# Two steps' values products into one bank, copied out together

### What does this kernel compute?

```python
q, k, v = heads(x @ Wq + bq), heads(x @ Wk + bk), heads(x @ Wv + bv)   # k, v repeated 4 times
scores = einsum('bhqd,bhkd->bhqk', q, k) / sqrt(16) + causal_mask
attn = softmax(scores)
out = einsum('bhqk,bhkd->bhqd', attn, v) @ Wo + bo
x = layernorm(x + out)
inter = silu(x/128 @ w_gate.T) * (x/128 @ w_up.T)
inter_q = trunc(clip(inter * 128, -128, 127))
down = inter_q @ w_down.T
x = layernorm(x + trunc(clip(down * 128, -128, 127)))
```

### What does the change do?

The values product of two steps is made at once, in the odd steps, into the two halves of bank 6; ScalarE copies the whole bank, 512 columns, once for two steps. The tile of probabilities has four slots in place of three. The maxima rows have one buffer in place of two, so their split waits for the transfer of the four steps before. The triangle later_keys is stored once, 128 wide, and read by the products as a broadcast. The rows of ones, of zeros and of maxima share one tile, and the sources of two transfers lose their brackets (left out below).

```diff
@@ -41,7 +41,7 @@
     UH = UNIT * REP
     QKV = D + 2 * KV * HD
     LAG2, LAGV = 6, 8
-    PROBS = 3
+    PROBS = 4
     SCALE = float(HD) ** -0.5
     PAIRED = (I_TILES - 1) // 2
     assert REP == 4 and C == 4 and QKV == 768 and N == 1024 and I_TILES % 2
...
@@ -122,10 +122,10 @@
         KB = 1024
         identity = keep("identity", [P, P], F32)
         identity_bf = keep("identity_bf", [P, P], BF16)
-        later_keys = keep("later_keys", [P, REP, P], BF16)
-        ones32 = keep("ones32", [32, T], F32)
-        zeros32 = keep("zeros32", [32, T], F32)
-        max_rows = keep("max_rows", [UH, 2, 2, T], F32R)
+        later_keys = keep("later_keys", [P, P], BF16)
+
+        rows = keep("rows", [P, 2, T], F32)
+        ones32, zeros32, max_rows = rows[32:64, 0, :], rows[64:96, 0, :], rows[0:UH].bitcast(F32R)
         neg_max = keep("neg_max", [P, 2, 2, UH], F32)
         b_cols = keep("b_cols", [P, 6], F32)
         sums = keep("sums", [P, 2, 32], F32)
...
@@ -152,7 +152,7 @@
         r_oc = region(4 * KB)
         r_q = region(32 * KB)
         r_k1 = region(32 * KB)
-        r_p = region(18 * KB)
+        r_p = region(24 * KB)
         KT = [tile("KT", [P, 2, KV, HALF], F32R, r) for r in (r_k0, r_k1)]
         QT = tile("QT", [P, H // 2, HALF], F32R, r_q)
         v_ones = tile("v_ones", [P, TT * KV, HD, 2], F32, r_v)
...
@@ -349,12 +349,12 @@
                 for r in range(2):
                     row = 3 + 32 * r
                     sp.dma_start(QT[row:row + W4 + 1:W4, pairs, :].bitcast(F32),
-                                 max_rows[:, u % 2, r, :].bitcast(F32)).then_inc(max_in[u % 2], 16)
+                                 max_rows[:, r, :].bitcast(F32)).then_inc(max_in[u % 2], 16)
 
             def outputs(group):
 
                 ch, gi = group // 2, group % 2
-                sp.wait_ge(o_out, 2 * group + 2)
+                sp.wait_ge(o_out, group + 1)
                 if ch >= 2:
                     sp.wait_ge(o_lo_done, ch - 1)
                 rows = slice(W4 * gi, W4 * gi + W4)
...
@@ -440,18 +440,20 @@
         @block.gpsimd
         def _(pool):
             nc.gpsimd.memset(zeros[:, :], 0.0).then_inc(zeros_set, 1)
-            nc.gpsimd.memset(ones32[:, :], 1.0).then_inc(const_rows, 1)
-            nc.gpsimd.memset(zeros32[:, :], 0.0).then_inc(const_rows, 1)
+            pool.wait_ge(zeros_set, 1)
+            nc.gpsimd.memset(ones32, 1.0).then_inc(const_rows, 1)
+            nc.gpsimd.memset(zeros32, 0.0).then_inc(const_rows, 1)
+            pool.wait_ge(const_rows, 2)
             nc.gpsimd.memset(KT[0][:, :, :, :].bitcast(F32), 0.0).then_inc(kt_zero, 1)
             nc.gpsimd.memset(identity[:, :], 0.0).then_inc(zeroed, 1)
             nc.gpsimd.memset(identity_bf[:, :], 0.0).then_inc(zeroed, 1)
-            nc.gpsimd.memset(later_keys[:, :, :], 0.0).then_inc(zeroed, 1)
+            nc.gpsimd.memset(later_keys[:, :], 0.0).then_inc(zeroed, 1)
             pool.wait_ge(zeroed, 3)
             for m in (identity, identity_bf):
                 nc.gpsimd.affine_select(out=m[:, :], in_=m[:, :], compare_op=ALU.not_equal, fill=1.0, base=0,
                                         pattern=[[-1, P]], channel_multiplier=1).then_inc(consts, 1)
-            nc.gpsimd.affine_select(out=later_keys[:, :, :], in_=later_keys[:, :, :], compare_op=ALU.is_ge, fill=MASKED,
-                                    base=0, pattern=[[0, REP], [-1, P]], channel_multiplier=1).then_inc(consts, 1)
+            nc.gpsimd.affine_select(out=later_keys[:, :], in_=later_keys[:, :], compare_op=ALU.is_ge, fill=MASKED,
+                                    base=0, pattern=[[-1, P]], channel_multiplier=1).then_inc(consts, 1)
             nc.gpsimd.memset(eps_col[:, :], LN_EPS).then_inc(consts, 1)
             nc.gpsimd.memset(v_ones[:, :, :, 1], 1.0).then_inc(consts, 1)
             nc.gpsimd.memset(QT[:, 4:H // 2, :].bitcast(F32), 0.0).then_inc(qt_zero_pool, 1)
...
@@ -589,7 +591,8 @@
                 keys_and_queries(s)
                 if s:
                     pe.wait_ge(max0, s)
-                mm(bank[0][:, :], identity_bf[:, :], later_keys[:, :, :].rearrange("p h k -> p (h k)"), True, False, True)
+                mm(bank[0][:, :].rearrange("p (h k) -> p h k", h=REP), identity_bf[:, :],
+                   later_keys[:, :].unsqueeze(1).to_broadcast([P, REP, P]), True, False, True)
                 for c in range(2):
                     last = mm(bank[0][:, c * T:(c + 1) * T], QT[:, pairs_of(s) + c, keys], KT[half][:, :, g, keys], False, c == 1, True)
                 last.then_inc(s0_done, 1)
...
@@ -602,7 +605,7 @@
                     mm(bank[1 + c][:, :], QT[:, pairs_of(s) + c, b * T + P:b * T + T], KT[half][:, :, g, b * T:b * T + T],
                        True, False, True)
                     mm(bank[1 + c][:, :].rearrange("p (h k) -> p h k", h=2)[:, :, P:T], identity_bf[:, :],
-                       later_keys[:, 0:2, :], False, True, True).then_inc(s1_done, 1)
+                       later_keys[:, :].unsqueeze(1).to_broadcast([P, 2, P]), False, True, True).then_inc(s1_done, 1)
 
             def transpose_maxima(u):
                 pe.wait_ge(*reader[0])
...
@@ -630,19 +633,22 @@
                 last.then_inc(st_done, 1)
 
             def pv(s):
-                half, g, b = at(s)
-                pe.wait_ge(masked, s + 1)
+
+                half, g, _ = at(s)
                 if s:
-                    pe.wait_ge(o_out, s)
+                    pe.wait_ge(o_out, s // 2)
                 if s % HSTEPS == 0:
                     pe.wait_ge(v_in, half + 1)
-                row = (4 * half + 2 * b) * KV + g
-                for j in range(REP):
-                    mm(bank[6][32 * j:32 * j + 32, 0:T], v_ones[:, row, :, :].rearrange("p d two -> p (d two)"),
-                       probs[:, s % PROBS, 0:3:2, j, :], True, False, True)
-                for j in range(REP):
-                    last = mm(bank[6][32 * j:32 * j + 32, P:T], v_ones[:, row + KV, :, :].rearrange("p d two -> p (d two)"),
-                              probs[:, s % PROBS, 1, j, :], False, True, True)
+                for b in range(2):
+                    row = (4 * half + 2 * b) * KV + g
+                    pe.wait_ge(masked, s + b + 1)
+                    for j in range(REP):
+                        mm(bank[6][32 * j:32 * j + 32, b * T:b * T + T], v_ones[:, row, :, :].rearrange("p d two -> p (d two)"),
+                           probs[:, (s + b) % PROBS, 0:3:2, j, :], True, False, True)
+                    for j in range(REP):
+                        last = mm(bank[6][32 * j:32 * j + 32, b * T + P:b * T + T],
+                                  v_ones[:, row + KV, :, :].rearrange("p d two -> p (d two)"),
+                                  probs[:, (s + b) % PROBS, 1, j, :], False, True, True)
                 last.then_inc(pv_done, 1)
 
             def project(tt, chunks):
...
@@ -689,8 +695,8 @@
                     transpose_maxima(i // UNIT - 1)
                 if LAG2 <= i < STEPS + LAG2:
                     scores_t(i - LAG2)
-                if i >= LAGV:
-                    pv(i - LAGV)
+                if i >= LAGV and (i - LAGV) % 2:
+                    pv(i - LAGV - 1)
                 if i in CHUNK_AT:
                     chunk(CHUNK_AT[i])
                 if i == V_AT:
...
@@ -708,7 +714,7 @@
             pe.wait_ge(exp_done, 3 * STEPS)
             for tt in range(TTH):
                 if tt == TTH - 1:
-                    pe.wait_ge(o_out, STEPS)
+                    pe.wait_ge(o_out, STEPS // 2)
                 transpose_x1(tt)
             for tt in range(TTH, TT):
                 project(tt, range(C - 1, C))
...
@@ -800,7 +806,7 @@
                 for a in range(3):
                     act.wait_ge(st_done, 3 * e + a + 1)
                     if a == 0 and e >= PROBS:
-                        act.wait_ge(pv_done, e - PROBS + 1)
+                        act.wait_ge(pv_done, (e - PROBS) // 2 + 1)
                     if a < 2:
                         dst = p[:, 0:3:2, a:REP:2, :].rearrange("p c h q -> p h c q")
                         src = bank[3 + a][:, :].rearrange("p (h c q) -> p h c q", h=2, c=2)
...
@@ -809,13 +815,12 @@
                         src = bank[5][:, :].rearrange("p (a c q) -> p a c q", a=2, c=2)
                     nc.scalar.activation(dst, src, ACT.Exp, scale=SCALE).then_inc(exp_done, 1)
 
-            def copy_o(e):
-                group, b = e // 2, e % 2
-                act.wait_ge(pv_done, e + 1)
-                if b == 0 and group >= 2:
+            def copy_o(group):
+                act.wait_ge(pv_done, group + 1)
+                if group >= 2:
                     ch = group // 2 - 1
                     act.wait_ge(o_in[ch % 2][group % 2], 32 * (ch // 2 + 1))
-                nc.scalar.copy(o_cols[:, group % 2, b * T:b * T + T], bank[6][:, 0:T]).then_inc(o_out, 1)
+                nc.scalar.copy(o_cols[:, group % 2, :], bank[6][:, :]).then_inc(o_out, 1)
 
```

(18 more changed lines are left out.)

### What did one profiled run look like?

How to read it: one execution, slowest core, us unless ns; L and a number is a source line. 1 busy time by engine, 2 the same in 40 slices (tenths; PEclk the granted TensorE clock), 3 DMA queues, 4 the chain that set the end, 5 groups by cost and what they waited for, 6 DMA issues and landing times.

```text
span 345.8 us, 5287 instructions
## 1 busy us (share of the span) xinstructions
PE 322.8 (93%) x1882; PEld 246.5 (71%) x1896; DVE 206.3 (60%) x382; ACT 149.2 (43%) x280; POOL 130.2 (38%) x96
## 2 busy tenths in 40 slices
PE   6979899999998899698897999999999999999992
PEld 3855677666665566575786888888888888888882
DVE  5947764766776574755895734435344353556675
ACT  6723254655563865554214534233342332242332
POOL 9904832324344796933450071244412440000000
PEclk9999999999999899999999899999999999999998
DMA  7787033331435485201005022220122000001112
GB/s 216 249 240 275 4 105 112 118 111 55 158 115 177 152 268 162 71 31 63 0 2 182 0 93 91 91 91 20 71 91 91 1 0 0 3 0 61 61 41 82
DMA packets 19069, 32.44 MB, mean 94 GB/s; under 512 B 4328, under 2 KB 5864, under 8 KB 19048
## 3 DMA queue, kind: packets, MB, share of 16 engines
q1 hardware_dynamic: 18152, 30.58, 26.3%
q10 hardware_dynamic: 896, 1.57, 1.5%
HBM read 17.04 MB, written 2.18 MB: 56 GB/s over the span
## 4 chain that ended last, share of the span: by engine, by line
PE 72%; DMA 8%; DVE 7%; SPq 6%; ACT 3%; issue 2%; POOL 0%; DVEq 0%
PE bank L531 71%; DMA o_sum<-o_cols 2%; DMA inverse_sums<-sums 2%; DMA wo_raw<-w_o 2%; DVE o_sum L1003 2%; DMA wqkv_raw<-w_qkv 1%; SPq L312 1%; DMA QT<-first_lo 1%; SPq L280 1%; DVE x1T_lo L1031 1%; SPq L351 1%; SPq L361 1%; ACT probs L810 1%; SPq L301 0%; SPq L384 0%
## 5 line engine op out<-in xcount | busy, mean ns | idle before, releaser
L531 PE MATMUL bank<-x1T_hi,gate_up_hi 128*128 128x512 f32 x176 | 69.3, 394 | 2.0 <-DVE x1T_lo L1031 2.0
L531 PE MATMUL bank<-x1T_hi,gate_up_lo 128*128 128x512 f32 x176 | 69.1, 393 | 0.0
L531 PE MATMUL bank<-x1T_lo,gate_up_hi 128*128 128x512 f32 x176 | 69.0, 392 | 0.0
L810 ACT ACTIVATE probs<-bank 128x512 f32<-128x512 f32 x96 | 50.5, 600 | 23.4 <-PE bank L531 23.4
L467 POOL TENSOR_SCALAR_AFFINE_SELECT probs<-probs 128x1024 f32<-128x1024 f32 x32 | 35.6, 1113 | 47.7 <-ACT probs L810 47.7
L489 POOL TENSOR_TENSOR gate_up_lo<-gate_up_raw,gate_up_hi 128x1024 fp32r<-128x1024 f32 x11 | 27.2, 2474 | 67.5 <-ACT gate_up_hi L830 67.5
L1087 DVE TENSOR_TENSOR val<-silu_g,bank 128x512 f32<-128x512 f32 x22 | 15.1, 687 | 56.1 <-PE bank L531 55.2
L531 PE MATMUL bank<-KT,QT 128*128 128x512 f32 (+1 forms) x128 | 40.2, 414 | 3.4 <-DVE neg_max L986 1.7
L986 DVE TENSOR_REDUCE neg_max<-bank 128x2 f32<-128x512 f32 x64 | 40.8, 678 | 0.0
L531 PEld LDWEIGHTS bank<-x1T_hi,gate_up_hi 128*128 128x128 f32 x176 | 33.4, 190 | 9.1 <-issue 2.2
L886 ACT ACTIVATE sign<-val 128x512 bf16<-128x512 f32 x22 | 13.9, 632 | 58.8 <-DVE val L1087 58.8
(11 more groups left out here) (102 smaller groups left out, 510.8 us busy)
## 6 DMA issues: line engine op xcount, KB each, us to landing
gate_up_raw<-w_gate_up SPq DMA_DIRECT2D x11, 512.0 KB, 3.5
w_down_raw<-w_down SPq DMA_DIRECT2D x11, 256.0 KB, 3.7
QT<-chunk_hi SPq DMA_DIRECT2D x10, 256.0 KB
o_raw<-o_cols SPq DMA_DIRECT2D x16, 128.0 KB
x<-x_tok SPq DMA_DIRECT2D x4, 512.0 KB, 5.4
out<-y SPq DMA_DIRECT2D x8, 256.0 KB, 2.0
wqkv_raw<-w_qkv SPq DMA_DIRECT2D x8, 192.0 KB, 4.4
QT<-first_hi SPq DMA_DIRECT2D x6, 256.0 KB
```

The costliest lines, as they stand in the source:

```text
L531: return nc.tensor.matmul(out, lhsT, rhs, start=start, stop=stop, skip_group_check=shared)
L810: nc.scalar.activation(dst, src, ACT.Exp, scale=SCALE).then_inc(exp_done, 1)
```

### How long did it take before?

| what | value |
|---|---|
| median of 3 runs | 349.72 us |
| profiled execution, device time | 347.82 us |
| its span in the trace | 345.8 us |
| TensorE matmul (PE) busy | 322.8 us, 93% |
| VectorE (DVE) busy | 206.3 us, 60% |
| ScalarE (ACT) busy | 149.2 us, 43% |
| GpSimd (POOL) busy | 130.2 us, 38% |
| copies bank 6 to o_cols, 128x256, 32 of them | 0.391 us each (median), 50.3 to 160.8 us |
| maxima: reduction of bank 0, 128x512 | 0.685 us each, 32 |
| maxima: reduction of banks 1 and 2, 128x512 | 0.678 us each, 64 |

### What did the forecast say?

The prediction took TensorE to bound the scores stage, VectorE close behind. Stops of 3.2 us, less 1.4 us of removed waits, plus about 0.2 us for the last copy, gave +2.0 us and 351.3 us; range 347.0 to 354.5 us.

### Did it help?

The kernel now needs 1.1% more time.

The changed kernel takes 351.50 us (median of 20 runs, 348.38 to 356.45), the kernel before 348.07 us (median of 20 runs beside them). The ratio is 1.011, with a 95% interval of 1.0074 to 1.0146: about 3.8 us slower, clear of the noise and under 2%. The ratio is formed from fast executions alone, so it is not quite the quotient of the two medians, which lie 3.4 us apart. The profiled execution of the changed kernel took 353.56 us, 2.1 us above its median, so its span (351.7 us, against 345.8 before) shows more than the usual difference.

What follows compares the result with a forecast made beforehand.

Steps and rivals of the forecast that it cites:

- a sum of +2.0 us: Whole kernel: 3.2 us of new TensorE stops, less 1.4 us of removed copy waits, plus about 0.2 us for the last copy.
- the mechanism: Scores stage: the values product leaves the even steps, so TensorE waits for VectorE's late reductions, 3.2 us in four counted places.
- TensorE as the bound, VectorE close behind: Scores stage: an ordinary step takes TensorE some 2.8 us, and VectorE, whose maxima free the score banks, is close behind.
- The stop behind the transposed maxima, 0.8 us each: Every fourth step: without the values product TensorE stands about 0.8 us for VectorE's second later reduction.
- The count of places: Steps 8 to 28: six places get the stop, an estimated 4.8 us; four were counted, 3.2 us.
- Nothing put down for the pair itself: Odd steps: the values product doubles, the number of products stays the same, and the sum has no term for pairing.
- Stops at steps 24 and 28 swallowed by waits that stand there anyway: Steps 24 and 28: stops left uncounted, as TensorE already waits there for probabilities (2.1 us) and the residual (2.7 us).
- The wait for the output copy, 1.4 us less: TensorE's wait for the narrow output copy, 1.4 us in two places, is removed by the wide copy.
- The longer last copy, 0.2 us: End of attention: the longer last output copy adds about 0.2 us.
- The small parts cost nothing: Probability slots, triangle and single maxima buffer: no visible cost to TensorE.

### Why was the prediction right, and where it missed?

The prediction said 351.3 us, from the median of three runs of the kernel before and a sum of +2.0 us. The two make 351.7; the 0.4 us between was not accounted for. Measured were 351.5 us and a ratio of 1.011, that is +3.8 us. The direction and the mechanism were right, and the sum was short by 1.8 us. That the absolute time came out within 0.2 us is luck: the 349.72 us of the three first runs lay 1.65 us above the median of twenty, 348.07, which made up for nearly all that the sum lacked.

**The main cause.** The values product of the even steps had been covering VectorE's late reductions of the maxima. With it gone TensorE arrives at the score banks before VectorE has read them, and stands. Measured between the transposes of the maxima of steps 12 and 24, four steps took 14.11 us before and 15.22 after, over the twelve steps 3.35 us, most of the loss of 3.8. With the single products and single copies put back, and the small parts of the change kept (the fourth slot of probabilities, the one buffer of maxima, the narrow triangle), the kernel took 348.40 us (ratio 0.9985) and 14.11 us per four steps. With single products and the wide copy it took 346.93 us (0.9938). With the pairs kept but moved from the odd into the even steps, the stretch took 13.77 us per four steps.

**TensorE as the bound, VectorE close behind: right.** One step's maxima take VectorE 0.69 + 1.28 = 1.97 us. A step without the values product and without a chunk takes TensorE about 1.9 us (from 87.06 to 88.93 in the changed kernel), so further work of VectorE ahead of the reductions in such a step ends in a stop. The reductions stood behind the split of the transposed maxima (0.41 + 0.41 us) or behind the low part of a chunk of the projection (0.74 us). The Trainium skill ("PSUM — Partial Sum Buffer", Engine vs sequencer instructions) says that the queues of ScalarE, VectorE and GpSimd are strictly first in, first out. By that rule the two reductions can't overtake the split. The trace agrees: in the changed kernel they start at 95.36 us, behind the second half of the split, which began at 95.02 and took 0.41 us (the two records overlap by 0.07). With the reductions put ahead of both in the changed kernel, four steps took 13.68 us; the same edit on the kernel before left 14.10 us there and its time where it was (ratio 0.9999).

**The stop behind the transposed maxima, 0.8 us each: right.** It measured 0.87 us.

**The count of places: missed.** The prediction put the stops in every fourth step, where the maxima are transposed, and counted four of them. That was only about half of the places. In steps 14, 18 and 22 VectorE takes the low part of a chunk between its reductions, and these steps are even too. The stop of step 18 costs 0.66 us, and the other two show the same printed wait to 0.01 us (0.16 and 0.15). Three of that size are about 2.0 us, the term that the sum lacked. The kernel before would have shown it: in its step 18 the low part stood at 85.55 us and the reductions behind it at 86.21, under the values product at 86.25:

```profile
85.55 0.74 DVE L962 SCALAR_TENSOR_TENSOR chunk_lo<-bank,b_cols,chunk_hi 128x512 fp32r<-128x512 f32 x1
86.21 1.28 DVE L986 TENSOR_REDUCE neg_max<-bank 128x2 f32<-128x512 f32 x2
86.25 0.86 PE L531 MATMUL bank<-probs,v_ones 128*32 128x256 f32 x16
```

Step 11 has a low part too, but it is odd and kept its pair, and no stop shows there. When the pairs were moved into the even steps, it showed one.

**Nothing put down for the pair itself: missed, the other way.** A pair occupies TensorE for 1.48 us up to the next scores, two singles 1.66, so each pair wins 0.18 us. The Trainium skill ("TensorEngine Tiling (Array Packing)", Key Properties) says that a change of tiling mode drains TensorE. The values products use the array in tiles of 128x32 and the scores in tiles of 128x128, so a pair halves the changes between these two. By that rule it should win some time. The 0.18 us agree with it, but no run here took a drain apart from other reasons for them.

**Stops at steps 24 and 28 swallowed by waits that stand there anyway: not contradicted, and not shown.** From the transposes of step 24 to those of step 28 the kernel before took 15.81 us and the changed one 16.54, from there to the next ones 11.17 and 10.50: together +0.06 us. In this stretch the wait for the probabilities fell from 2.1 to 0.7 us, and a new stop of 1.3 us for the maxima of bank 0 came. But the changed kernel with single products from step 32 on, which does the same work up to there, took 25.20 us for the whole stretch where the changed one took 27.04. So one pair of traces can't settle a term of this size.

**The wait for the output copy, 1.4 us less: mis-sized.** It fell by 0.7 us, from 1.4 to 0.7. With single products and the wide copy it fell by 0.4.

**The longer last copy, 0.2 us: right.** The wait behind the transposes of x, for the last part of the attention's output (oT_lo), was 1.21 us before and 1.43 after. It is 1.40 with single products and the wide copy, and 1.21 with single products and single copies.

**The small parts cost nothing: right within the noise.** All of them together, without the pairing, gave 0.9985 (0.9938 to 1.0032).

**The sum again.** Between steps 12 and 24: 3 x (0.87 + 0.66 - 0.36) = 3.5 us, measured 3.35. Step 8 adds about 0.3 us (14.59 to 14.92 us up to step 12). That makes 3.7 us by step 24, against 3.8 for the whole. What comes behind step 24 is less clear. The profiled execution of the changed kernel lost another 3.0 us up to the transposes of x, of which some 1.6 went to eight products at the lower clock (0.43 in place of 0.23 us each, with a granted clock of 0.83 on the mean of 150 to 160 us). The one with single products from step 32 on won 0.7 us back in that stretch. That the rest cancels in the usual execution would fit the total, but is not shown.

**What stays open.** Between steps 12 and 24 the paired kernel without its stops is faster than the kernel before, by 0.43 us per four steps with VectorE's order turned and by 0.34 with the pairs in the even steps. Still it is not faster over all: the first took 349.58 us (ratio 1.0043, 1.0000 to 1.0086), the second 348.49 us (1.0049, 1.0004 to 1.0093). So of the 1.1% the removal of the stops regained 0.6 to 0.7. In both TensorE waited after step 24 for the maxima's rows to land (1.8 and 4.8 us), which their own shifts explain in part. Whether a paired kernel without such a shift would beat the one before was not tried.

### What carries over to other kernels?

When work of the engine that sets the pace is moved between iterations, ask what it was covering: in a loop of banks that a second engine must empty, compare in each iteration, not on average, the first engine's time with all that the second does there. Go through every extra instruction of the second engine (each split, low part, division) and mark the iterations in which it stands ahead of the one that frees a bank; the iteration that loses its cover should be none of them. Gathering the copies and gathering the products are two changes: here the first alone measured 0.6% under the kernel before, barely clear of the noise, and the second cost more than it gave.

### What was not expected of the hardware?

Two groups of sixteen small products in a row took 1.48 us up to the next scores, against 0.83 us for one group: 0.18 us less for each pair. A single 512-column copy of ScalarE took 0.59 us against 0.39 for 256 columns, so the copy of a pair is 0.19 us shorter. The 32 copies took 12.5 us and the 16 wide ones 9.4, yet ScalarE's busy time on the page went only from 149.2 to 149.1.

A short transfer of the sums out of ScalarE's outputs, issued between loads of the output weights, took 5.75 us to land in the changed kernel (the chain of waits: start us, us, what), and VectorE stood for it ahead of its maxima, which gave the one stop of 1.3 us:

```profile
112.54 5.75 DMA sums<-o_cols
...
118.38 0.35 DVE sums L1008
118.73 0.56 DVE neg_max L983
...
119.34 6.71 PE bank L533 x50
```

In the kernel before the same transfer was issued at 108.38 us, and VectorE took the sums at 113.60, after 5.2 us. There TensorE stood until 113.59 for the probabilities, so the late maxima cost it nothing of their own.
